# Cross-attention with a routed feed-forward layer: transpositions in pairs, loads on another queue, and other slots for the doubled row pieces

## The chip, the core and the metric

The kernel runs on one core of a Trainium2 chip. The metric is the time of one execution on the device in microseconds (us), as the median of several runs; a smaller number is better. One further execution was profiled, and all rows below come from it.

## The reference

For 4 batches of 256 queries of width 512 and a context of 1601 rows of width 512, in float32:

```
x = x + Attention(layernorm(x), ctx, ctx)      # 32 heads of 16, 8 shared key/value heads
x = x + sum over 2 of 16 experts of w_e * Down_e(silu(Gate_e(h)) * Up_e(h)),  h = layernorm(x)
# Attention: softmax(q k^T / 4) v per head, then the output matrix Wo
```

The result needs float32 accuracy, so the kernel splits an operand into a coarse part ("hi") and the rest ("lo") and forms three products of the parts.

## The kernel before, in words

The program has four stages that each write a list of instructions for each engine: project, attend, mix and experts. There is no scheduler: the order of an engine's instructions is the order in the code, and semaphores join the engines. TensorE (PE) multiplies and transposes, ScalarE (ACT) copies PE's results out and takes exponentials, VectorE (DVE) forms the "lo" parts and the row maxima, GpSimd (POOL) splits weights, and DMA queues are fed by SyncE (SP) and by ACT.

**project** works through 15 jobs (`JOBS`, numbered 0 to 14): twelve of 512 context rows, one of the context's tails, number 3, and two of 512 queries, numbers 5 and 8. A key job makes values in three groups of four matmuls (parts of the v product), then keys in three groups (the k product), then four transpositions of the values. Between these stand eight *hooks*, numbered 0 to 7: hook 0 ahead of the v product, hooks 1 to 3 after its groups, hooks 4 to 6 after the groups of the k product, and hook 7 after the transpositions of the values. What is done at a hook is written in tables: `TILE_HOOK` gives the hooks at which a set of four transpositions (line 383, `turn`) prepares one of four row tiles of the next job; `W_HOOKS` the 22 sets that transpose weights of the experts (line 396, `turn_weights`); `ROW_HOOKS` the 28 early *row steps* of the attention (two matmuls, line 1034, whose row maxima DVE takes with one reduction, line 1192). ACT copies each transposed set (line 519 or 537) and DVE subtracts (line 616). From the third job on, the sets of row tiles use two PSUM banks in turn, so the set for tile t waits until tile t - 2 is subtracted. Row steps share one PSUM buffer, so each waits for the reduction of the one before.

At the start, SP queues two of the four tiles of job 0, the key and value weights, then waits until the rows of job 1 have landed (`tok_loaded[1]`, line 309) and queues raw expert weights 0 and 1, the query weights Wq in two halves, and raw weights 2 and 3. Raw weight 4 waits until POOL has split Wq (`w_ready`, line 272). ACT queues the other two tiles of job 0, the rows of job 1 after its first copy, and after its fourth copy the rows of job 2 and four tiles of x (`load_x`).

**attend** has 32 groups (batch and key head), four to a turn of a loop. A group has 13 *slots* t = 0 to 12, one for each 128 context rows. In a slot, PE does the scores (two matmuls, line 1054), the product of probabilities and values of the slot two before (line 1073), and row steps of a later group: 16 *pairs of pieces* are spread over the 13 slots, so three slots hold two pairs. A pair stands in *place* 0 (ahead of the scores) or place 1 (between scores and value product); `units` (line 784) says which. ACT takes the exponentials of each half of the scores (line 1126), and after those of slot 1 it copies the finished value product of the group before out of its bank (`take_pv`, line 1143); the first value product of the new group, in slot 2, waits for that copy (`pv_free`). A score bank is one of three and waits for the exponential that last read it.

The order in one slot of the loop:

```
rows_of_slot(h, i, t, 0, last)
scores(h, i, t)
rows_of_slot(h, i, t, 1, last)
p_v(h, *divmod(TILES * i + t - BEHIND, TILES))
```

**mix** and **experts** follow and are not touched.

Of the kernel before, what the change touches and what calls it, by code (L numbers as in the profile page):

```python
# [26 lines left out]
P = 128  # L27
# [28 lines left out]
BEHIND = 2  # L56
FIRST_PAIRS = PAIRS * (FIRST_AHEAD + BEHIND) // TILES
# [51 lines left out]
def project(nc, k):  # L109
# [104 lines left out]
    def cols(n):  # L214
# [4 lines left out]
    TILE_HOOK = {0: 0, 1: 1, 3: 2, 5: 3}  # L219
    W_TILES = 3 * FC + 1  # L220
    W_PLACES = [(n, hook) for n in (1, 2, 3, 4, 6, 7) for hook in (2, 4, 6, 7)]
    W_HOOKS = {place: at for at, place in enumerate(W_PLACES[:W_TILES])}
    ROW_PLACES = [(QUERIES[1], m) for m in range(C)] + [(n, hook) for n in range(QUERIES[1] + 1, N_JOBS)
                                                        for hook in (0, 2, 4, 5)]
    SCORE_PLACE = (N_JOBS - 1, 6)
    ROW_HOOKS = {place: step for step, place in enumerate(ROW_PLACES)}
    assert len(ROW_HOOKS) == EARLY and len(W_HOOKS) == W_TILES
# [27 lines left out]
    def tokens(n, j, c):  # L255

        part = slice(P * c, P * (c + 1))
        return x_tok[j][:, part] if n in QUERIES else tok[v_no(n) % 2][0:rows(n), j, part]

# [3 lines left out]
    def sync(sp):  # L263
# [45 lines left out]
        sp.wait_ge(tok_loaded[1], 16)  # L309
# [3 lines left out]
        load_weights(3, k.wq)  # L313
        for n in range(2, RING):
            load_raw(n)
# [53 lines left out]
    def tensor(pe):  # L369
# [38 lines left out]
        def beside(n, hook):  # L408

            if hook in TILE_HOOK:  # L410
                turn(n + 1, TILE_HOOK[hook])
            if (n, hook) in W_HOOKS:
                turn_weights(W_HOOKS[n, hook])
            rows_beside(n, hook)
            if (n, hook) == SCORE_PLACE:
                pe.wait_ge(turn_lo, 4 * N_JOBS)
                k.first_scores(pe)
# [73 lines left out]
    def scalar(act):  # L491
        act.sem_inc(v_free, 1)

        def load(v):

            if v >= len(V_JOBS):
                return
            kind, b, r = JOBS[V_JOBS[v]]
            if kind == "tails":
                src = k.ctx[:, SK - LAST:SK, :].rearrange("b p d -> p b d")  # L500
            else:
                src = k.ctx[b, 4 * P * r:4 * P * (r + 1), :].rearrange("(t p) d -> p t d", p=P)
            nc.scalar.dma_start(tok[v % 2][0:rows(V_JOBS[v]), :, :], src).then_inc(tok_loaded[v % 2], 16)

        def load_x(u):

            for j in range(4):
                nc.scalar.dma_start(x_tok[j][:], x_rows[P * (4 * u + j):P * (4 * u + j + 1), :]
                                    ).then_inc(x_tok_loaded[j], 16)

        def turn(n, j):
# [8 lines left out]
            if j == 3 and n not in QUERIES:  # L520
                load(v_no(n) + 2)
            if j == 3 and n in (0, QUERIES[0]):
# [1244 lines left out]
```

## Time and profile before

| | us |
|---|---|
| median of 3 runs (lowest, highest) | 840.39 (839.42, 844.0) |
| the profiled execution's own time | 835.39 |
| its span, first to last instruction | 833.9 |
| span up to about 164: project | 164 |
| 164 to 655: the loop of attend | 491 |
| 655 to 679: the last slots of attend | 24 |
| 679 to the end: mix and experts | 155 |

The span is 1.49 us below that execution's own time, and that time 5.00 us below the median of the runs. The matmuls' ends in the profile are modelled, so that a group of matmuls can seem to overlap the next; the starts of instructions are what is compared below.

### The profile page before, as it was taken

To read this page: it belongs to the slowest core of one execution; us is meant where nothing else is said; L and a number is where in the kernel's file an instruction comes from. 1 tells how busy PE (TensorE), PEld (TensorE's weight loads), DVE (VectorE), ACT (ScalarE), POOL (GpSimd) and SP (SyncE) were. 2 spreads that over 40 slices of the span, in tenths; PEclk is the share of its full clock that TensorE was granted. 3 is DMA by queue.
4 is the path that set the end of the run, shared out by engine and by line. 5 is a ranking of instruction groups with operands and counts; after the bars stand their busy time and mean duration, and the time that the engine had idled before them with its cause. 6 is when DMAs were issued, how large, how long until landed. Compare 5 with 4: busy or idle time off the path is not lost.

```text
span 833.9 us, 19913 instructions
## 1 busy us (share of the span) xinstructions
PE 816.0 (98%) x6682; PEld 464.8 (56%) x6682; DVE 650.0 (78%) x861; ACT 556.0 (67%) x1031; POOL 111.0 (13%) x271
## 2 busy tenths in 40 slices
PE   8899999999999999999999999999999999999997
PEld 7788777544444444444444444444444458788886
DVE  3346577599999999999999999999999988533434
ACT  4555433388888888888888888888888963211111
POOL 2810100203000200200200200110020312000000
PEclk9999999999999999999999999999999999999999
DMA  8898575152232233223223322322230030000101
GB/s 300 268 327 230 160 199 168 60 138 50 67 87 60 47 90 75 47 64 83 65 61 66 85 61 48 95 57 60 74 77 24 22 128 14 1 0 1 51 0 51
DMA packets 56276, 74.22 MB, mean 89 GB/s; under 512 B 14109, under 2 KB 38173, under 8 KB 56241
## 3 DMA queue, kind: packets, MB, share of 16 engines
q1 hardware_dynamic: 48720, 59.06, 27.4%
q10 hardware_dynamic: 7521, 14.69, 5.5%
q8 instruction: 23, 0.38, 0.2%
q14 instruction: 12, 0.10, 0.1%
HBM read 56.02 MB, written 17.70 MB: 88 GB/s over the span
## 4 chain that ended last, share of the span: by engine, by line
PE 90%; DMA 3%; ACT 2%; issue 2%; POOL 1%; DVE 1%; POOLq 0%; SPq 0%; ACTq 0%
PE psum L1073 28%; PE psum L102 26%; PE psum L1034 17%; PE psum L1054 14%; PE psum L383 2%; DMA wraw<-in_L_xattn_Wq_dram 2%; PE psum L396 1%; POOL vg L843 1%; PE psum L1107 1%; ACT probs L1161 1%; DMA tok<-in_ctx_dram 1%; ACT probs L1126 0%; PE psum L485 0%; PE psum L479 0%; PE psum L1574 0%
## 5 line engine op out<-in xcount | busy, mean ns | idle before, releaser
L1192 DVE TENSOR_REDUCE piece_max<-psum 128x2 f32<-128x804 f32 x512 | 488.5, 989 | 32.9 <-PE psum L1034 31.1
L1126 ACT ACTIVATE probs<-psum 128x512 f32<-128x512 f32 x790 | 429.2, 597 | 62.3 <-PE psum L1054 35.1
L1073 PE MATMUL psum<-probs,vg 128*32 128x256 f32 (+1 forms) x3328 | 264.4, 391 | 5.8 <-POOL vg L843 4.1
L1034 PE MATMUL psum<-ks,qs 48*128 48x402 f32 x1024 | 208.5, 399 | 0.9 <-DVE piece_max L1192 0.9
L1054 PE MATMUL psum<-qs,ks 50*128 50x512 f32 x790 | 177.3, 434 | 0.5 <-ACT probs L1126 0.5
L1034 PEld LDWEIGHTS psum<-ks,qs 48*128 48x128 f32 x1024 | 96.3, 183 | 109.7 <-issue 65.4
L1073 PEld LDWEIGHTS psum<-probs,vg 128*32 128x32 f32 (+1 forms) x3328 | 66.5, 107 | 124.2 <-ACT probs L1126 96.6
L1054 PEld LDWEIGHTS psum<-qs,ks 50*128 50x128 f32 x790 | 84.0, 180 | 65.6 <-ACT probs L1126 65.0
L616 DVE TENSOR_TENSOR tokTlo<-psum,tokThi 128x512 fp32r<-128x512 f32 (+1 forms) x60 | 39.7, 671 | 47.0 <-ACT tokThi L519 46.9
L519 ACT ACTIVATE tokThi<-psum 128x512 fp32r<-128x512 f32 (+1 forms) x60 | 34.5, 587 | 43.8 <-PE psum L383 43.8
L843 POOL COPY vg<-v 128x192 f32 (+1 forms) x64 | 15.2, 268 | 307.5 <-PE psum L1073 307.2
L849 POOL TENSOR_TENSOR tick<-eps 128x1 f32<-128x1 f32 x80 | 19.0, 237 | 190.0 <-DVE neg_max L1174 165.0
L1604 ACT ACTIVATE tanh<-psum 128x512 f32<-128x512 f32 x14 | 8.4, 598 | 50.3 <-PE psum L102 50.3
L102 PE MATMUL psum<-tokThi,whi 128*128 128x512 f32 (+1 forms) x132 | 37.9, 409 | 0.6 <-DVE tokTlo L616 0.5
L1611 ACT ACTIVATE h_hi<-h_full 128x512 fp32r<-128x512 f32 x14 | 8.8, 632 | 43.3 <-DVE h_full L1636 43.3
L102 PE MATMUL psum<-tokThi,wlo 128*128 128x512 f32 (+1 forms) x132 | 37.4, 405 | 0.0
L102 PE MATMUL psum<-tokTlo,whi 128*128 128x512 f32 (+1 forms) x132 | 37.1, 403 | 0.0
L1625 DVE SCALAR_TENSOR_TENSOR gated<-tanh,psum 128x512 f32<-128x512 f32 x14 | 9.6, 686 | 27.7 <-ACT tanh L1604 27.7
L383 PE MATMUL psum<-ident,tok 128*128 128x128 f32 (+1 forms) x208 | 30.4, 275 | 0.0
L635 DVE TENSOR_TENSOR outlo<-psum,outhi 128x512 fp32r<-128x512 f32 (+1 forms) x21 | 14.2, 676 | 19.8 <-ACT outhi L554 19.8
L554 ACT ACTIVATE outhi<-psum 128x512 fp32r<-128x512 f32 (+1 forms) x21 | 12.3, 586 | 24.5 <-PE psum L102 21.2
L383 PEld LDWEIGHTS psum<-ident,tok 128*128 128x128 f32 (+1 forms) x208 | 25.7, 144 | 4.9 <-issue 0.2
(157 smaller groups left out, 734.3 us busy)
## 6 DMA issues: line engine op xcount, KB each, us to landing
ks<-k_parts SPq DMA_DIRECT2D x64, 200.1 KB, 3.8
tok<-in_ctx_dram ACTq DMA_DIRECT2D x11, 1024.0 KB, 6.7
ks<-k_parts SPq DMA_DIRECT2D x64, 100.1 KB, 3.5
qs<-q_parts SPq DMA_DIRECT2D x64, 64.0 KB, 3.1
raw_pv<-pv SPq DMA_DIRECT2D x32, 128.0 KB, 2.6
k_parts<-outhi SPq DMA_DIRECT2D x12, 256.0 KB, 3.5
k_parts<-outlo SPq DMA_DIRECT2D x12, 256.0 KB, 4.0
x_tok<-in_x_dram ACTq DMA_DIRECT2D x8, 256.0 KB, 6.8
```

The source lines that it names most:

```text
L102: mm = pe.matmul(out, lhsT(p, c), rhs(q, c), start=first and i == 0, stop=last and i == len(steps) - 1)
L383: mm = pe.transpose(turn_bank(t)[:, P * c:P * c + np_], tokens(n, j, c), k.ident[0:np_, 0:np_])
L519: nc.scalar.activation(tokT[n % 2][0][:, :, np_ * j:np_ * (j + 1)], src, ACT.Copy).then_inc(turn_hi, 1)
L616: nc.vector.tensor_tensor(lo, src, hi.bitcast(F32), ALU.subtract).then_inc(turn_lo, 1)
L635: nc.vector.tensor_tensor(out[i % 2][1][:, 0:width_], kq_bank[i % 2][:, 0:width_], out[i % 2][0][:, 0:width_].bitcast(F32), ALU.subtract). ...
L843: nc.gpsimd.tensor_copy(vg[i % 2][0:rows, t0:t1, 0:HD], src.rearrange("p o t d -> p (o t) d")).then_inc(v_ready, 1)
L849: nc.gpsimd.tensor_tensor(tick[:, n:n + 1], k.eps[:], k.eps[:], ALU.add)
L1034: mm = pe.matmul(bank[:, half, 0:PIECE], qs[i % FOUR][rows, P * j:P * (j + 1)], ks[i % FOUR][rows, STARTS[piece]:STARTS[piece] + PIECE], s ...
L1054: pe.matmul(score_bank[n % HALVES % 3][0:keys(t), :], ks[i % FOUR][ROWS * half:ROWS * half + SROWS, P * t:P * t + keys(t)], qs[i % FOUR][R ...
L1073: mm = pe.matmul(pv_bank[32 * j:32 * (j + 1), :], vg[i % 2][0:keys(t), t, :], probs[s % FOUR][0:keys(t), S * j:S * (j + 1)], start=t == 0, ...
L1126: nc.scalar.activation(probs[s % FOUR][0:keys(t), HALF * half:HALF * (half + 1)], score_bank[n % HALVES % 3][0:keys(t), :], ACT.Exp, scale ...
L1192: nc.vector.tensor_reduce(both[:, :, step:step + 1], bank[:, :, 0:PIECE], AX.X, ALU.max).then_inc(rows_free, 1)
```

## The change

It does three things.

In project, the sets of four transpositions are joined in pairs. The two first row tiles of the next job are turned at hook 0 and the other two at hook 3, in place of one each at hooks 0, 1, 3 and 5. The weights are turned two sets at a time: at hook 6 of job 1, and at hooks 2 and 6 of jobs 2, 3, 4, 6 and 7, in place of one set each at hooks 2, 4, 6 and 7 from job 1 on. The row steps stand at hooks 1, 3, 5 and 7 (1, 3, 4 and 5 in the last job) in place of 0, 2, 4 and 5, and within a hook they come ahead of the transpositions and no longer behind them.

At the start, SP queues the rows of job 1 itself, right behind the key and value weights, and no longer waits for them; it also queues the first four tiles of x, behind Wq.

In the loop, `PHASE` moves the sequence of pairs. By `units`, the doubled slots are t = 0, 4 and 9 before and t = 2, 7 and 11 after. The place changes too: single pairs stand in place 1 in slots 1, 2, 5, 6 and 10 and in place 0 in slots 3, 7, 8, 11 and 12 before; in place 0 in slots 1, 5, 6, 9 and 10 and in place 1 in slots 0, 3, 4, 8 and 12 after.

```diff
+PHASE = 4
-    TILE_HOOK = {0: 0, 1: 1, 3: 2, 5: 3}
+    TILE_HOOK = {0: (0, 1), 3: (2, 3)}
-    W_PLACES = [(n, hook) for n in (1, 2, 3, 4, 6, 7) for hook in (2, 4, 6, 7)]
-    W_HOOKS = {place: at for at, place in enumerate(W_PLACES[:W_TILES])}
+    W_PLACES = [(1, 6)] + [(n, hook) for n in (2, 3, 4, 6, 7) for hook in (2, 6)]
+    W_HOOKS = {place: (2 * at, 2 * at + 1) for at, place in enumerate(W_PLACES)}
     ROW_PLACES = [(QUERIES[1], m) for m in range(C)] + [(n, hook) for n in range(QUERIES[1] + 1, N_JOBS)
-                                                        for hook in (0, 2, 4, 5)]
+                                                        for hook in ((1, 3, 5, 7) if n < N_JOBS - 1 else (1, 3, 4, 5))]
...
+    def load(queue, v):
+
+        if v >= len(V_JOBS):
+            return
+        kind, b, r = JOBS[V_JOBS[v]]
+        if kind == "tails":
+            src = k.ctx[:, SK - LAST:SK, :].rearrange("b p d -> p b d")
+        else:
+            src = k.ctx[b, 4 * P * r:4 * P * (r + 1), :].rearrange("(t p) d -> p t d", p=P)
+        queue.dma_start(tok[v % 2][0:rows(V_JOBS[v]), :, :], src).then_inc(tok_loaded[v % 2], 16)
+
+    def load_x(queue, u):
+
+        for j in range(4):
+            queue.dma_start(x_tok[j][:], x_rows[P * (4 * u + j):P * (4 * u + j + 1), :]).then_inc(x_tok_loaded[j], 16)
...
         load_weights(0, k.wv, D + P)
         load_weights(1, k.wk, D)
-        sp.wait_ge(tok_loaded[1], 16)
+        load(nc.sync, 1)
         load_raw(0)
         load_raw(1)
         load_weights(2, k.wq)
         load_weights(3, k.wq)
+        load_x(nc.sync, 0)
         for n in range(2, RING):
             load_raw(n)
...
         def beside(n, hook):                       # of PE
 
-            if hook in TILE_HOOK:
-                turn(n + 1, TILE_HOOK[hook])
-            if (n, hook) in W_HOOKS:
-                turn_weights(W_HOOKS[n, hook])
             rows_beside(n, hook)
+            for j in TILE_HOOK.get(hook, ()):
+                turn(n + 1, j)
+            for at in W_HOOKS.get((n, hook), ()):
+                turn_weights(at)
...
             if j == 3 and n not in QUERIES:
-                load(v_no(n) + 2)
-            if j == 3 and n in (0, QUERIES[0]):
-                load_x(0 if n == 0 else 1)
+                load(nc.scalar, v_no(n) + 2)
+            if j == 3 and n == QUERIES[0]:
+                load_x(nc.scalar, 1)
...
         turn(0, 0)
-        act.wait_ge(first_loaded[1], 16)
-        load(1)
...
     def units(part, place):
 
-        at = PLACES * part + place
-        return range(PAIRS * at // (PLACES * TILES), PAIRS * (at + 1) // (PLACES * TILES))
+        at = PLACES * part + place + PHASE
+        return range(PAIRS * at // (PLACES * TILES) - PAIRS * PHASE // (PLACES * TILES),
+                     PAIRS * (at + 1) // (PLACES * TILES) - PAIRS * PHASE // (PLACES * TILES))
```

ACT and DVE follow PE's order at each hook in the same way.

## Rows read from the trace of the kernel before

**Rows 1.** Windows: busy us of PE, PEld, DVE, ACT, POOL; clock; DMA share, GB/s.

```profile
0.00:164.00 164.00, 156.89 (x865) 122.45 (x865) 89.91 (x140) 73.96 (x138) 31.82 (x43) 1.00 0.71 215
164.00:655.00 491.00, 485.81 (x4868) 210.39 (x4871) 463.28 (x549) 429.30 (x813) 63.51 (x214) 1.00 0.30 69
```

**Rows 2.** Timeline of PE, start of project: start, length, instruction, [idle before, releaser].

```profile
17.78 1.20 PE L102 MATMUL psum<-tokThi,whi 128*128 128x512 f32 x4 [0.54 <-DVE tokTlo L616]
...
26.64 0.66 PE L396 MATMUL psum<-ident,raw 128*128 128x128 f32 x4 [0.81 <-DMA raw<-in_L_ffn_g_dram]
...
32.47 0.66 PE L396 MATMUL psum<-ident,raw 128*128 128x128 f32 x4 [1.84 <-DMA raw<-in_L_ffn_g_dram]
```

**Rows 3.** Chain of waits, first 60 us: start, length, what.

```profile
6.27 4.92 DMA tok<-in_ctx_dram
...
12.57 13.52 DMA wraw<-in_L_xattn_Wq_dram
```

**Rows 4.** Timeline of PE in project: product groups, transpositions and row steps.

```profile
61.63 1.03 PE L383 MATMUL psum<-ident,tok 128*128 128x128 f32 x8
62.42 1.17 PE L102 MATMUL psum<-tokThi,whi 128*128 128x512 f32 x4
...
65.25 0.60 PE L383 MATMUL psum<-ident,tok 128*128 128x128 f32 x4
...
101.71 0.45 PE L1034 MATMUL psum<-ks,qs 48*128 48x402 f32 x2
102.09 0.66 PE L383 MATMUL psum<-ident,tok 128*128 128x128 f32 x4
103.25 0.45 PE L1034 MATMUL psum<-ks,qs 48*128 48x402 f32 x2 [0.51 <-DVE piece_max L1192]
103.63 1.19 PE L102 MATMUL psum<-tokThi,whi 128*128 128x512 f32 x4
...
105.02 1.18 PE L102 MATMUL psum<-tokTlo,whi 128*128 128x512 f32 x4
106.13 0.45 PE L1034 MATMUL psum<-ks,qs 48*128 48x402 f32 x2
...
110.40 0.60 PE L383 MATMUL psum<-ident,tok 128*128 128x128 f32 x4
110.93 0.44 PE L1034 MATMUL psum<-ks,qs 48*128 48x402 f32 x2
...
113.70 0.50 PE L102 MATMUL psum<-tokThi,whi 128*128 128x512 f32 x1
...
153.59 0.45 PE L1034 MATMUL psum<-ks,qs 48*128 48x402 f32 x2 [0.37 <-DVE piece_max L1192]
```

**Rows 5.** Timeline of PE in the loop: the value products of single slots.

```profile
179.66 0.64 PE L1073 MATMUL psum<-probs,vg 65*32 65x256 f32 x8
...
181.09 0.64 PE L1073 MATMUL psum<-probs,vg 128*32 128x256 f32 x8 [0.17 <-ACT pv L1143]
...
182.27 0.64 PE L1073 MATMUL psum<-probs,vg 128*32 128x256 f32 x8
...
183.64 0.64 PE L1073 MATMUL psum<-probs,vg 128*32 128x256 f32 x8
...
224.53 0.64 PE L1073 MATMUL psum<-probs,vg 128*32 128x256 f32 x8
```

**Rows 6.** Timeline of ACT in the loop: first exponential of two slots.

```profile
179.58 0.60 ACT L1126 ACTIVATE probs<-psum 128x512 f32<-128x512 f32 x1
...
224.63 0.60 ACT L1126 ACTIVATE probs<-psum 128x512 f32<-128x512 f32 x1 [0.28 <-PE psum L1054]
```

**Rows 7.** DMA: one window, and two answers on the tile raw (SP's issues; two landings).

```profile
14.00:16.00 2.00, 2.00 (x14) 1.64 (x13) 1.48 (x3) 0.91 (x2) 0.00 (x0) 1.00 1.05 407
...
L281 SPq DMA_DIRECT2D raw<-in_L_ffn_g_dram x7: 328/432/2280, 11.2 to 30.5; - x7
...
DMA to landing us min/median/max: 6.6/7.1/7.6
```

More of the change, by code:

```diff
@@ L218, in project @@
     WARM = 8
-    TILE_HOOK = {0: 0, 1: 1, 3: 2, 5: 3}
+    TILE_HOOK = {0: (0, 1), 3: (2, 3)}
     W_TILES = 3 * FC + 1
-    W_PLACES = [(n, hook) for n in (1, 2, 3, 4, 6, 7) for hook in (2, 4, 6, 7)]
-    W_HOOKS = {place: at for at, place in enumerate(W_PLACES[:W_TILES])}
+    W_PLACES = [(1, 6)] + [(n, hook) for n in (2, 3, 4, 6, 7) for hook in (2, 6)]
+    W_HOOKS = {place: (2 * at, 2 * at + 1) for at, place in enumerate(W_PLACES)}
     ROW_PLACES = [(QUERIES[1], m) for m in range(C)] + [(n, hook) for n in range(QUERIES[1] + 1, N_JOBS)
-                                                        for hook in (0, 2, 4, 5)]
+                                                        for hook in ((1, 3, 5, 7) if n < N_JOBS - 1 else (1, 3, 4, 5))]
     SCORE_PLACE = (N_JOBS - 1, 6)
     ROW_HOOKS = {place: step for step, place in enumerate(ROW_PLACES)}
-    assert len(ROW_HOOKS) == EARLY and len(W_HOOKS) == W_TILES
+    assert len(ROW_HOOKS) == EARLY and 2 * len(W_HOOKS) == W_TILES
     NORM_PLACES = (((2, 2), (2, 4), (2, 6), (3, 1), (3, 3), (3, 5)), ((6, 0), (6, 2), (6, 4), (6, 5), (6, 6), (6, 7)))
@@ L492, in scalar @@
         act.sem_inc(v_free, 1)
[L494 to L509, printed above, removed]
         def turn(n, j):
@@ L539, in beside @@
         def beside(n, hook):
-            if hook in TILE_HOOK:
-                turn(n + 1, TILE_HOOK[hook])
-            if (n, hook) in W_HOOKS:
-                copy_weights(W_HOOKS[n, hook])
+            for j in TILE_HOOK.get(hook, ()):
+                turn(n + 1, j)
+            for at in W_HOOKS.get((n, hook), ()):
+                copy_weights(at)
             u, part = NORM_HOOKS.get((n, hook), (None, None))
@@ L618, in beside @@
         def beside(n, hook):
-            if hook in TILE_HOOK:
-                turn(n + 1, TILE_HOOK[hook])
-            if W_HOOKS.get((n, hook)) == 3 * FC:
+            if (n, hook) in ROW_HOOKS:
+                k.early_step_dve(dve, ROW_HOOKS[n, hook])
+            for j in TILE_HOOK.get(hook, ()):
+                turn(n + 1, j)
+            if 3 * FC in W_HOOKS.get((n, hook), ()):
                 dve.wait_ge(w_copied, W_TILES)
@@ L626, in beside @@
                                         ).then_inc(gate_lo, 1)
-            if (n, hook) in ROW_HOOKS:
-                k.early_step_dve(dve, ROW_HOOKS[n, hook])
             if (n, hook) in NORM_HOOKS:
```

## The prediction

> **What bounds the kernel now.** I read the windows by stage first. PE is busy 157 of 164 us in project and 486 of 491 us in the loop; DVE (463) and ACT (429) are below it there [rows 1]. So PE sets the end in both stages that the change touches, and time can come only from PE's waits or from its cost of going from one kind of instruction to another. In the loop the other two engines have little room, though.
>
> Next I went through PE's timeline at the start of project. Three waits stand out: 0.54 us for the last subtraction of job 1's tiles, then 0.81 and 1.84 us for raw expert weights [rows 2]. The chain of waits says why the weights are late. SP sits until job 1's rows, issued at 6.27, land at 11.19; only then does it queue Wq, whose second half is issued at 12.57 and lands 13.52 us later [rows 3]. Raw weights 2 and 3 stand behind it in the queue, and raw weight 4 behind POOL's split of it.
>
> Then I read the later jobs, where row steps are mixed in, and there compared starts with starts, since modelled ends hide part of each wait [rows 4]. Last, the loop: for each slot the distance between value products, and where ACT's exponentials stand beside them [rows 5, 6].
>
> **Part one, the waits at the start.** The reader is to see that the 0.54 falls because job 1's last tile is now turned at hook 3, one product group and one set earlier. The 0.81 and 1.84 fall because raw weights 2 and 3 are now wanted in job 2 and not in job 1, number 4 at job 2's hook 6 and not at its hook 2, and because Wq is issued without SP's wait. Sum 0.54 + 0.81 + 1.84 = 3.2. A group of four matmuls lasts 1.17 by its modelled end, yet three of them take (65.25 - 62.42) / 3 = 0.94 each [rows 4]; the two waits that follow a group are therefore 0.2 longer than they look. Gain 3.6 us; at least 3.2.
>
> The reordering can give some of it back. SP now issues job 1's rows (1.0 MB), raw 0 and 1 (0.5), Wq (1.0), x (1.0), raw 2 and 3 (0.5) one after another, while job 2's rows (1.0) are still issued by ACT after its fourth copy. PE wants them at the set ahead of the product at 17.78, that is at 17.78 - 0.54 - 0.79 = 16.4 [rows 2, 4]. Two raw tiles of 0.25 MB each landed 6.6 and 7.6 us after SP issued them [rows 7], though 0.5 MB at the 407 GB/s of that time [rows 7] is 1.2 us: they stood behind what ACT had issued earlier. If job 2's rows likewise stand behind all that SP has issued, 3.0 + 1.0 = 4.0 MB follow job 1's rows. Those were issued at 6.27 and landed at 11.19 before [rows 3]; issued some 3 us earlier they land at about 8 (an estimate). At 407 GB/s the 4.0 MB need 9.8 us, to 18: a wait of 1.5. At 0.31 (half way to the stage's mean of 215 in [rows 1]) 12.9 us, to 21: a wait of 4.5. If they share the engines at once, there is none. An issue on SP took 0.33 to 2.28 us, 0.43 in the middle [rows 7]; the long ones mean that SP may not have put all of it in front. I take 0.5, between none and the lower of the two; bounds 0 and 4.5.
>
> Of this the Trainium skill, in "DMA: Bandwidth & Descriptors", section "Queues, rings and completion order", says that an engine takes turns between the queue rows that have work, packet by packet. The landing of the raw tiles [rows 7] looks more like order of issue. By the page the wait would be 0 and the forecast 0.5 lower.
>
> **Part two, pairs of sets.** A set alone with one product group behind it costs 105.02 - 103.63 = 1.39 [rows 4]. Two sets together cost 62.42 - 61.63 = 0.79, and a group among groups 0.94, so two of each cost 2.67 and not 2.78. Each set that gives up a gap of its own saves at most 0.11; the row just used follows a row step and is a little high, so perhaps a third of that. Three sets in each of six jobs (1 to 4, 6, 7): between 0 and 2.0 us, I take 0.6. The copies on ACT and the subtractions now come two at a time; they lie beside the following groups. The set for tile t waits for tile t - 2, so a pair at hook 0 waits for the pair of hook 3, which has the whole k product (three groups, 2.8 us) as cover; without that cover it costs the old 0.54 again.
>
> **Part three, row steps.** A job with row steps takes 113.70 - 103.63 = 10.07 [rows 4]. After the change its gaps hold: R, nothing, R and two sets, nothing, R, and at the end value sets, R and two sets. From the rows: a group that ends at a row step 1.11 (105.02 to 106.13), three of them 3.33; a group followed by a group 0.94, two: 1.88; the sixth between 0.94 and 1.11; a row step to a group 0.38 (103.25 to 103.63), two: 0.76; a row step to a set 0.38 (101.71 to 102.09), two: 0.76; a pair of sets to a group 0.79, two: 1.58; value sets to a row step 0.53 (110.40 to 110.93). Sum 9.78 to 9.95, a gain of 0.12 to 0.29 a job; I take 0.2, over five jobs 1.0. Most comes from the order: a row step behind a set starts 0.53 after it, a set behind a row step 0.38.
>
> Twice a row step waited for DVE, 0.51 at the end of job 8 and 0.37 at the end of job 13 [rows 4], because two row steps, or a subtraction and a row step, came close together. With steps at hooks 1, 3, 5, 7 at least one group and one set lie between two of them. The first wait was 103.25 - 102.09 - 0.53 = 0.63 by starts; with the same 0.1 on the second, 1.1 us go. The last job then holds four steps in place of three, but the one in front of it is gone; that evens out.
>
> **Part four, the slots of the loop.** A single slot takes 182.27 - 181.09 = 1.18, a doubled one 183.64 - 182.27 = 1.37, so a pair costs 0.19; slot 2 takes 181.09 - 179.66 = 1.43 [rows 5]: 0.25 of waiting for ACT's copy of the finished product. It happens in 30 groups. Putting a second pair into slot 2, ahead of the waiting product, looks like filling that gap. But slot 1's pair moves from place 1 to place 0, ahead of the scores. With place 1 the first exponential starts 0.08 before that slot's value product (179.58, 179.66); with place 0 it starts 0.10 behind it (224.63, 224.53) [rows 5, 6]. The copy stands behind both exponentials on ACT, so it shifts by the same 0.18, and the first value product can come 1.43 + 0.18 = 1.61 after the last. The doubled slot's own work is 1.37: a wait of 0.24 in place of 0.25. The gain is 0.01 x 30 = 0.3 us. Both ends: none, or 0.19 x 30 = 5.7 if the copy doesn't shift. At a turn's end, PE's scores wait for an exponential in the same way, and there too both move together.
>
> **Sum.** 3.6 - 0.5 + 0.6 + 1.0 + 1.1 + 0.3 = 6.1 us. The profiled execution took 835.39, so 829.3; the runs' median is 5.0 above it, so 840.4 - 6.1 = 834.3.
>
> **The rivals.**
> - *The gap in slot 2 is filled.* For it: PE's order puts the pair ahead of the waiting product. Against: the shift of 0.18. Then 834.3 - 5.4 = 828.9.
> - *Job 2's rows come last in the queues.* For it: the order of the landings in [rows 7]. Against: SP's long issues. With 4.5 in place of 0.5: 838.3, within half a per cent of before.
> - *DVE falls behind in slot 7 (slower).* That slot is now doubled, and the transposition of the maxima stands between its reductions; DVE is 94% busy in the loop [rows 1]. If one row step a group then waits as at 103.25 (0.51), 30 groups cost 15: 849.6. It makes the kernel slower from 6.1 / 30 = 0.20 a group on. Against: before, too, a doubled slot was followed by close single ones (slots 4 and 5, 9 and 10), and no such wait shows between the value products read.
> - *The clock falls.* At the end of a job 20 transpositions now follow one another (two weight sets, the values, two row sets), where there were 16. In all windows the granted clock is 1.00, the 2.4 GHz level [rows 1, 7]. At the lower level one v product (2.83) would take twice that; at six job ends 17 us: 851. The Trainium skill, "TensorE: Matmul & The Clock Gate", section "Part 4: PE-mode transpose", says that transpositions do not count as PE work for the clock in the way matmuls do. The trace shows no fall behind its 16.
>
> **The numbers.** Forecast 0.54, gap filled 0.10, rows last 0.19, DVE late 0.09, clock 0.03, else 0.05. The forecast's own range is 831 to 837.5. With the second and third rival, 828 to 839. Half a per cent, 4.2 us, is about what a measurement tells from no change, so faster means below 836.2: most of the forecast, the filled gap and a quarter of the third, 0.65; same 0.25; slower 0.10.
>
> **What would show it.** Right: no wait for raw weights; first loop scores some 6 us earlier; jobs 9 to 12 near 9.9; slot 2 at 1.6 and slots 4 and 9 at 1.18. Wrong: a wait for job 2's rows near 16.5; slot 2 at 1.4; a slot after 7 above 1.2; a clock below 1.00.

## The result, and the profile after

The changed kernel takes 826.74 us (median of 4 runs, 826.44 to 827.28), the kernel before 839.9 (4 runs beside them, 835.32 to 844.0): a ratio of 0.9854, 95% interval 0.9812 to 0.9895. The forecast was 834.3 with 828 to 839, so it is faster, as said, and by more than the stated range allowed. The profiled execution took 826.6 us, its span is 824.9; before it was 835.39 and 833.9. The two spans differ by 9.0 us, where the sum of the prediction said 6.1, and the two medians by 13.2. Both distances have to be explained, and they have different causes.

Windows by stage of the changed kernel, with the columns of [rows 1]. Project ends 6 us earlier, the loop's window is 3 us shorter, and the clock is at 1.00, the 2.4 GHz level, in both:

```profile
0.00:158.00 158.00, 154.42 (x867) 121.70 (x867) 88.53 (x140) 71.66 (x138) 31.57 (x43) 1.00 0.72 223
158.00:646.00 488.00, 483.14 (x4866) 209.27 (x4863) 465.23 (x549) 428.71 (x812) 63.48 (x214) 1.00 0.29 69
```

The next lines are PE's timeline at the start of project, to be read against [rows 2]. The 0.54 and the two waits for raw weights are gone: both pairs of raw weights are turned without idle time. In their place PE waits 0.30 for job 2's rows:

```profile
15.33 0.60 PE L497 MATMUL psum<-ident,vT 128*128 128x128 f32 x4
16.23 1.09 PE L401 MATMUL psum<-ident,tok 128*128 128x128 f32 x8 [0.30 <-DMA tok<-in_ctx_dram]
...
23.54 1.03 PE L414 MATMUL psum<-ident,raw 128*128 128x128 f32 x8
...
27.52 1.03 PE L414 MATMUL psum<-ident,raw 128*128 128x128 f32 x8
```

The same timeline around the row steps, to be read against [rows 4]. Job 8 now ends without the wait of 0.51 for DVE: a row step and the pair of sets behind it lead straight to the next product. But in the last job the first row step behind a group waits for DVE, so the wait at 153.59 in [rows 4] has moved and has not gone:

```profile
96.84 0.45 PE L1034 MATMUL psum<-ks,qs 48*128 48x402 f32 x2
97.21 1.09 PE L401 MATMUL psum<-ident,tok 128*128 128x128 f32 x8
98.06 1.17 PE L103 MATMUL psum<-tokThi,whi 128*128 128x512 f32 x4
...
146.96 1.19 PE L103 MATMUL psum<-tokThi,whi 128*128 128x512 f32 x4
148.54 0.45 PE L1034 MATMUL psum<-ks,qs 48*128 48x402 f32 x2 [0.38 <-DVE piece_max L1192]
```

The same timeline in the loop, from slot 12 of one group to slot 2 of the next, to be read against [rows 5]. Subtracting the starts of the value products (L1073) gives the slots: slot 12 takes 187.23 - 186.10 = 1.13, slots 0 and 1 take 1.18 and 1.17, and slot 2, now with two pairs, 191.19 - 189.58 = 1.61:

```profile
186.10 0.64 PE L1073 MATMUL psum<-probs,vg 128*32 128x256 f32 x8
186.67 0.45 PE L1054 MATMUL psum<-qs,ks 50*65 50x512 f32 x2
186.95 0.35 PE L1034 MATMUL psum<-ks,qs 48*128 48x402 f32 x2
187.23 0.64 PE L1073 MATMUL psum<-probs,vg 128*32 128x256 f32 x8
...
188.41 0.64 PE L1073 MATMUL psum<-probs,vg 128*32 128x256 f32 x8
...
189.58 0.64 PE L1073 MATMUL psum<-probs,vg 65*32 65x256 f32 x8
190.15 0.45 PE L1034 MATMUL psum<-ks,qs 48*128 48x402 f32 x2
190.44 0.40 PE L1054 MATMUL psum<-qs,ks 50*128 50x512 f32 x2
190.68 0.35 PE L1034 MATMUL psum<-ks,qs 48*128 48x402 f32 x2
191.19 0.64 PE L1073 MATMUL psum<-probs,vg 128*32 128x256 f32 x8 [0.16 <-ACT pv L1143]
```

Where the 9.0 us came from, by starts in PE's timeline of the two profiles:

| stretch | before | after | difference |
|---|---|---|---|
| span's start to first product | 8.84 | 7.87 | -0.97 |
| from there to job 2's value sets | 29.30 | 25.64 | -3.66 |
| jobs 3 and 4 | 16.64 | 16.28 | -0.36 |
| jobs 5 (queries) and 6 | 22.32 | 22.46 | +0.14 |
| jobs 7, 8 (queries) and 9 | 35.24 | 34.03 | -1.21 |
| jobs 10 to 13 | 40.28 | 39.78 | -0.50 |
| last job, to the loop's first value product | 12.26 | 12.86 | +0.60 |
| 30 groups of the loop | 489.94 | 487.49 | -2.45 |
| last two groups and tail | 179.06 | 178.46 | -0.60 |

The stretches do not hold quite the same work. Counted in the two timelines, the stretch to job 2's value sets holds six sets of weights after and seven before, and jobs 7 to 9 hold one more; jobs 7 to 9 hold seven row steps and not eight, and the last job five and not four. By [rows 4] a set of weights costs about 0.4 (two with a group behind them 0.79) and a row step between two groups 1.11 + 0.38 - 0.94 = 0.55.

Over 28 groups the mean of a group fell from 16.340 to 16.258. A pair still costs 0.19 wherever it stands: slots 4, 9 and 0 lose 0.189, 0.189 and 0.193 on average, slots 7, 11 and 2 gain 0.182, 0.187 and 0.186. The largest part of what is left is slot 12, 1.185 before and 1.132 after.

### The profile page after: what moved, and what is told of

Read it like the earlier page. It is cut to its first block, busy times and chain, and to the rows that moved or that the text cites. A ratio compares the mean times of both kernels' runs of the same rounds, so it can differ in the third digit from the quotient of the medians.

```text
span 824.9 us, 19913 instructions
## 1 busy us (share of the span) xinstructions
PE 811.0 (98%) x6682; PEld 462.9 (56%) x6682; DVE 650.7 (79%) x861; ACT 553.7 (67%) x1031; POOL 110.7 (13%) x271
## 4 chain that ended last, share of the span: by engine, by line
PE 90%; ACT 3%; issue 3%; DMA 1%; DVE 1%; ACTq 0%; POOL 0%; POOLq 0%
PE psum L103 26%; PE psum L1073 26%; PE psum L1034 16%; PE psum L1054 15%; PE psum L401 3%; ACT pv L1143 1%; DMA tok<-in_ctx_dram 1%; PE psum L414 1%; ACT probs L1126 1%; PE psum L1107 1%; ACT probs L1161 1%; PE psum L497 1%; PE psum L503 0%; PE psum L1574 0%; PE psum L461 0%
## 5 line engine op out<-in xcount | busy, mean ns | idle before, releaser
L1073 PE MATMUL psum<-probs,vg 128*32 128x256 f32 (+1 forms) x3328 | 264.4, 391 | 5.6 <-ACT pv L1143 5.0
L1054 PE MATMUL psum<-qs,ks 50*128 50x512 f32 x790 | 175.5, 429 | 0.0
L1073 PEld LDWEIGHTS psum<-probs,vg 128*32 128x32 f32 (+1 forms) x3328 | 66.5, 107 | 123.2 <-ACT probs L1126 98.5
L615 DVE TENSOR_TENSOR tokTlo<-psum,tokThi 128x512 fp32r<-128x512 f32 (+1 forms) x60 | 37.6, 667 | 22.4 <-ACT tokThi L520 22.3
L520 ACT ACTIVATE tokThi<-psum 128x512 fp32r<-128x512 f32 (+1 forms) x60 | 32.0, 587 | 29.8 <-PE psum L401 29.7
L1636 DVE TENSOR_TENSOR h_full<-psum,gated_up 128x512 f32<-128x512 f32 x14 | 9.7, 692 | 22.7 <-PE psum L1574 22.7
L401 PE MATMUL psum<-ident,tok 128*128 128x128 f32 (+1 forms) x208 | 27.1, 272 | 0.4 <-DMA tok<-in_ctx_dram 0.3
```

What stands on the lines that cost most here:

```text
L401: mm = pe.transpose(turn_bank(t)[:, P * c:P * c + np_], tokens(n, j, c), k.ident[0:np_, 0:np_])
L520: nc.scalar.activation(tokT[n % 2][0][:, :, np_ * j:np_ * (j + 1)], src, ACT.Copy).then_inc(turn_hi, 1)
L615: nc.vector.tensor_tensor(lo, src, hi.bitcast(F32), ALU.subtract).then_inc(turn_lo, 1)
L1054: pe.matmul(score_bank[n % HALVES % 3][0:keys(t), :], ks[i % FOUR][ROWS * half:ROWS * half + SROWS, P * t:P * t + keys(t)], qs[i % FOUR][R ...
L1073: mm = pe.matmul(pv_bank[32 * j:32 * (j + 1), :], vg[i % 2][0:keys(t), t, :], probs[s % FOUR][0:keys(t), S * j:S * (j + 1)], start=t == 0, ...
```

## The experiments

With all these kernels the kernel before ran 79 times in all (833.1 to 855.81, median 836.86). Its executions differ from each other by more than most of these changes are worth, for a reason that the experiments show; so each profile was also read by the starts of its instructions.

**The loop alone.** Before, with the new places of the pairs:

```diff
+PHASE = 4
...
-        at = PLACES * part + place
-        return range(PAIRS * at // (PLACES * TILES), PAIRS * (at + 1) // (PLACES * TILES))
+        at = PLACES * part + place + PHASE
+        return range(PAIRS * at // (PLACES * TILES) - PAIRS * PHASE // (PLACES * TILES),
+                     PAIRS * (at + 1) // (PLACES * TILES) - PAIRS * PHASE // (PLACES * TILES))
```

> The kernel before with the new places of the pairs in the loop alone; the projection is as before. Theory A (the copy of the finished product shifts with the exponentials, so that the pair in slot 2 does not fill the gap, and only small change is left): against before's profiled span 833.9, the span falls by the 2.5 us that the loop gave in the changed kernel (0.08 a group) and some 0.4 in the last slots, to about 831; slot 2 is at 1.61, slots 4 and 9 at 1.18, slot 12 at 1.13. Theory B (the loop's gain comes from the projection's changed end, that is, from another phase of the engines at the loop's entry): no gain, 834. Theory C on the scatter of the runs before (835 to 844): if the scatter arises in the loop, the runs of this kernel stand close together; if it arises in the projection, they scatter by some 8 us as before's do.

Measured: 832.6 (12 runs, 831.25 to 835.27) against 836.13 (26 runs, 833.1 to 855.81), ratio 0.9946 (0.9919 to 0.9973). The slots are those of the changed kernel (1.61, 1.18, 1.13), a later group takes 16.14. The first group takes 19.09, though. The windows of PE (busy, clock, DMA share, GB/s) say why: behind a short wait at the loop's start the granted clock falls to half, the 1.2 GHz level, for some 7 us, and single slots take 2.05 to 2.07 in place of 1.18:

```profile
162.00:164.00 2.00, 1.68 (x9) 1.00 0.29 108
164.00:166.00 2.00, 2.00 (x13) 0.64 0.42 155
166.00:168.00 2.00, 2.00 (x14) 0.50 0.30 80
168.00:170.00 2.00, 2.00 (x14) 0.50 0.82 171
```

PE's timeline there:

```profile
163.20 0.45 PE L1036 MATMUL psum<-ks,qs 48*128 48x402 f32 x2 [0.32 <-issue]
...
164.49 1.07 PE L1075 MATMUL psum<-probs,vg 128*32 128x256 f32 x8
...
166.54 1.08 PE L1075 MATMUL psum<-probs,vg 128*32 128x256 f32 x8
```

Without those 19.09 - 16.14 = 2.95 us the span of 833.8 would be 830.9, as theory A said. Where the scatter arises isn't settled by these runs: it is smaller than before's, not absent.

**The projection alone.** The changed kernel with `PHASE = 0`.

> The changed kernel with the loop's pairs put back to slots 4, 8, 12 of a group (PHASE 0), so the projection's part alone. Theory A: first loop scores at 155.5 as in the changed kernel (161.5 before), the loop as before (16.34 a group), span about 827.9. Theory B (projection and loop interact): the loop keeps 16.26 a group and the span stays at 825. Theory C on the scatter: if the waits at the start of the projection make the runs of before differ, these runs lie within 1 us; if the loop does, they scatter by some 8 us.

Measured: 832.68 (9 runs, 829.37 to 849.0), ratio 0.9926 (0.9895 to 0.9956). The loop's groups take 16.16 to 16.25, and 16.65 to 16.69 at a turn's end, as before, so the loop doesn't profit from the projection. The profiled execution has the clock's fall too: first group 20.60, 4.4 too long, so 828.7 without it. Theory A holds; the scatter is as wide as before's, so the waits that the projection lost are not its main cause.

**The pair of slot 1 behind its scores.**

```diff
+        if part == (1 + FIRST_AHEAD) % TILES:
+            place = 1 - place
```

> The changed kernel with one thing moved in the loop: the single pair of slot 1 is put behind that slot's scores (place 1) and not ahead of them, so that the exponentials of slot 1 and the copy behind them are not shifted, while slot 2 keeps its two pairs. Theory A (the gap in slot 2 was not filled because slot 1's pair moved ahead of the scores): slot 2 takes 1.43 and not 1.61, 0.18 a group over 30 groups or 5.4 us less, span about 819.5. Rival (the wait follows from ACT's own backlog, or from DVE, wherever PE issues the pair): slot 2 stays at 1.6 or slot 1 takes over what slot 2 loses; span within 1 us of 825.

Measured: 826.39 (6 runs, 824.51 to 832.45), slot 2 at 1.54 on average over 28 groups, 0.07 less and not 0.18. PE's weight loads, PE and ACT of this kernel, slot 2:

```profile
208.74 0.19 PEld L1036 LDWEIGHTS psum<-ks,qs 48*128 48x128 f32 x2 [0.29 <-DVE piece_max L1194]
```

```profile
207.58 0.64 PE L1075 MATMUL psum<-probs,vg 65*32 65x256 f32 x8
...
209.12 0.64 PE L1075 MATMUL psum<-probs,vg 128*32 128x256 f32 x8
```

```profile
208.47 0.39 ACT L1145 ACTIVATE pv<-psum 128x256 f32<-128x256 f32 x1
```

ACT's copy ends at 208.86. In the changed kernel the copy was this one:

```profile
190.66 0.39 ACT L1143 ACTIVATE pv<-psum 128x256 f32<-128x256 f32 x1
```

There the value product came 0.14 behind the copy's end (190.66 + 0.39, 191.19), which gives 209.00 here. It comes at 209.12, because the second pair of slot 2 had to wait for the reduction of slot 1's pair, which is now issued later. So the copy was the last wait in the changed kernel, and here DVE ends 0.1 later. Both theories missed the size.

**The loads alone.** Before, with job 1's rows and x issued by SP:

```diff
-        sp.wait_ge(tok_loaded[1], 16)
+        load(nc.sync, 1)
...
+        load_x(nc.sync, 0)
...
-        act.wait_ge(first_loaded[1], 16)
-        load(1)
```

> The kernel before with the loads alone reordered: job 1's rows and x are issued by SP without a wait, ACT issues neither; hooks and loop as before. Theory A (SP's wait made Wq and the raw weights late): the waits of 0.81 and 1.84 for raw weights shrink to nothing or nearly so, 2 to 2.7 us, the 0.54 for the subtraction stays, and the first product starts up to 1 us earlier since ACT issues nothing between its copies; span about 830.5. Rival (the raw weights are late because they are wanted too early, whatever the queue does): the two waits stay above 1 us in sum, span 832 to 834. On the scatter: if SP's wait or the order of the loads causes it, these runs lie within 1 to 2 us; otherwise some 8 us.

Measured: 832.16 (12 runs, 831.25 to 850.9), ratio 0.9943 (0.9918 to 0.9969), span 831.0. Both waits for raw weights are gone, and 1.14 is waited for job 2's rows. The first product came at 9.04, not earlier. Theory A holds for the weights, not for the first product. Ten of the 12 runs lie between 831.25 and 832.74, the others at 834.51 and 850.9. That is nearly the narrow scatter which the expectation tied to SP's wait; but with three long runs in nine the projection alone, which has the same loads, did not repeat it.

**The hooks alone.** The changed kernel's hooks with before's loads and before's loop.

> The changed kernel's hooks (pairs of sets, later raw weights, row steps at 1, 3, 5, 7) with before's loads (SP waits for job 1's rows, ACT issues job 1's rows and x) and before's loop. Theory A (waits 2.7 to 3.2 of raw weights fall by the later places alone, the 0.54 by the hook): the first loop scores come at 156 to 156.5 against 161.5 before, so nearly the whole gain of the projection comes from the hooks, and the loads give 0.5 or less. Rival (the gain at the start is that of the loads): a wait of 0.5 or more for raw weights stays and the first loop scores come at 158 or later. In the middle jobs 9.97 a job in both.

Measured: 838.8 (10 runs, 835.43 to 848.07), ratio 1.0036 (0.9992 to 1.008): no gain. Theory A fell. PE's timeline and one window show why:

```profile
35.52 1.11 PE L413 MATMUL psum<-ident,raw 128*128 128x128 f32 x4 [3.22 <-DMA raw<-in_L_ffn_g_dram]
37.38 1.12 PE L413 MATMUL psum<-ident,raw 128*128 128x128 f32 x4 [0.74 <-DMA raw<-in_L_ffn_g_dram]
```

```profile
36.00:38.00 2.00, 1.26 (x6) 0.50 0.98 377
```

Raw weight 4 is wanted later, but with SP's old wait it is later still (issued at 30.49; in the changed kernel at 24.03), and the clock falls behind the long wait. The hooks gain only with the loads.

**The row steps put back.** The changed kernel with the row steps at their old hooks and behind the sets.

```diff
-                                                        for hook in ((1, 3, 5, 7) if n < N_JOBS - 1 else (1, 3, 4, 5))]
+                                                        for hook in (0, 2, 4, 5)]
...
-            rows_beside(n, hook)
             for j in TILE_HOOK.get(hook, ()):
                 turn(n + 1, j)
             for at in W_HOOKS.get((n, hook), ()):
                 turn_weights(at)
+            rows_beside(n, hook)
```

> The changed kernel with the row steps of the projection back at hooks 0, 2, 4, 5 and behind the sets, as before; pairs of sets, loads and loop as changed. It measures the row steps alone, from the query product of job 8 to the first loop scores: 73.40 in the changed kernel (82.15 to 155.55), 74.53 before (86.97 to 161.50). Theory F (the row steps gave what lies between, and the DVE wait only moved from the end of job 13 to the start of the last job): 74.0 to 74.6 here. Rival (the pairs of sets gave it, and the place of the row steps nothing): 73.4 to 73.6 here.

Measured: 828.35 (one run). From the query product at 82.04 to the first loop scores at 157.41 are 75.37: more than either theory said, and 1.97 more than the changed kernel's 73.40. With pairs of sets, row steps at the old places wait for DVE at the ends of the jobs (0.16 at 142.63 in its trace), and a job takes 10.39. So beside pairs the moved row steps are worth about 2 us, and pairs beside row steps at the old places cost 75.37 - 74.53 = 0.8.

**The clock's falls: the changed kernel again, PE's gap filled, the gap made longer.** The first has no edit; the second is before with five matmuls of the identity in PE's gap; the third is the changed kernel with two small copies on ACT ahead of the loop's first exponential.

```diff
         pe.wait_ge(vg_ones, 2)
+        for _ in range(5):
+            pe.matmul(row_bank[0][:, 0, 0:P], k.ident[:], k.ident[:], start=True, stop=True)
```

```diff
+        stall = sem("stall")
+        for i in range(2):
+            nc.scalar.activation(pv[i][:, 0:P], k.ident[:], ACT.Copy).then_inc(stall, 1)
+        act.wait_ge(stall, 2)
         exponential(0, 0, 1)
```

> The changed kernel once more, without an edit, beside runs of before on the same chip. Theory D (the scatter of before's runs is the granted clock falling to 0.50 for some 7 us behind PE's wait at the loop's entry, in a part of the executions; the changed kernel has the same wait there, so it is as liable): among these runs some lie 3 us or more above the lowest, as with before, and the lowest are near 826. Rival (the change itself removes the falls): all runs within 1 us of 826.7. For the start of the projection: the first product came at 7.87 in the one profile of the changed kernel and at 8.62 to 9.07 in five other profiles, two of them with the same loads; if that 1 us is chance and not the change, it is at 8.6 or later here.

> The kernel before with five more matmuls of the identity (128 columns each) that write an unused bank on PE between the last job's scores and the loop, where PE waits 0.52 for the first exponentials. Theory D: PE has no gap there, the clock does not fall behind it, so the runs of 840 and more vanish: all within 1 us or so of the lowest, near 835, median 835 to 835.5 where before's is 836 to 840. Rival (the falls have another cause than this gap, such as the change from one kind of matmul to the other): runs of 838 to 855 stay, in about half.

> The changed kernel with two more small copies on ACT (128 columns each, and a wait for them) ahead of the loop's first exponential, so that PE waits longer at the loop's entry, by an estimated 0.5 to 0.8 us. Theory D: the longer gap makes the clock fall in most executions; the granted clock is 0.50 for some 7 us behind the gap and the time is 826.7 + 0.7 + 3 to 4.4, about 831. Rival (the gap has nothing to do with it): 827.4 in all runs, clock 1.00 behind the gap.

Measured: the changed kernel again 826.77, 827.12, 827.7, 828.04 and 832.44. With the gap filled before takes 835.52 (11 runs, 833.23 to 838.2), beside 833.93 to 854.17 (27 runs) without; the long runs vanish, though the rest still spread over 5 us where theory D wanted about 1. With the longer gap the changed kernel takes 833.01 (10 runs, 827.39 to 837.08), nine of the ten at 830.15 or more, eight of them with a mean granted clock of 0.996 or less. Windows of PE in that kernel:

```profile
160.00:162.00 2.00, 1.37 (x6) 0.82 0.70 262
162.00:164.00 2.00, 2.00 (x15) 0.50 0.00 0
```

Of the 79 runs of before 27 lie above 838.6. Were the filled kernel as liable, 11 runs without one would come 1 time in 100 ((52/79)^11). The mean granted clock, which is on record for 75 of the 79, says the same: it is 0.994 or less in 27 of them, and 0.997 or more in all 11 filled ones. Theory D holds: the gap at the loop's entry brings these falls, and the changed kernel has them too. In the profile of the changed kernel again the start was early once more, 7.91.

Whether the changed kernel is as liable is another question. The gap itself is not the same, PE's timeline before and after:

```profile
163.77 0.99 PE L1054 MATMUL psum<-qs,ks 50*128 50x512 f32 x2 [0.52 <-ACT probs L1126]
```

```profile
157.59 0.45 PE L1034 MATMUL psum<-ks,qs 48*128 48x402 f32 x2 [0.29 <-issue]
```

With the new places a pair of pieces stands in the gap, which cuts it in two. In the kernels with the new places and no edit at the loop's entry, 4 of 36 executions have a mean clock of 0.994 or less, against before's 27 of 75. This was not an experiment of its own, so it is a sign and no proof that the change makes the falls rarer.

**Slot 12: the pair swapped, then the weights widened.** The first is before with slot 12's pair behind its scores, by an edit like that of slot 1. The second is the changed kernel with the last tile's scores from 128 columns; these are in part other keys, so that kernel computes another result and only its times are of use.

```diff
-            pe.matmul(score_bank[n % HALVES % 3][0:keys(t), :],
-                      ks[i % FOUR][ROWS * half:ROWS * half + SROWS, P * t:P * t + keys(t)],
+            at = min(P * t, SK - P)
+            pe.matmul(score_bank[n % HALVES % 3][0:P, :],
+                      ks[i % FOUR][ROWS * half:ROWS * half + SROWS, at:at + P],
```

> The kernel before with the single pair of slot 12 put behind that slot's scores (place 1) and not ahead of them; nothing else. In the changed kernel slot 12 took 1.13 and not 1.185, which the prediction didn't foresee. Theory E (the first instruction behind a value product shows its weight load: 0.130 for the last tile's scores, which have 65 columns, and 0.183 for a pair's or another tile's 128; when the scores come second their load lies under the pair's matmuls): slot 12 falls to 1.13 here too, 0.053 x 30 = 1.6 us of span. Rival (slot 12 is short in the changed kernel because it follows the doubled slot 11, whose products leave ACT ahead): slot 12 stays at 1.18 to 1.19 here. Slots 4, 9, 0 and 2 as before in both.

> The changed kernel with the scores of the last tile of keys computed from 128 columns of keys (the last 128, so the scores are those of other keys and the output changes) in place of its 65; the same number of matmuls, of the same 512 columns out. Theory E (slot 12 is 0.053 shorter than a single slot because its scores come first behind the value product and their weights load in 0.130 and not 0.183): slot 12 goes from 1.13 back to 1.18 to 1.19, and the load of its scores' weights from 0.130 to 0.183. Rival (slot 12 is short because of what ACT or DVE has left over from the doubled slot 11): slot 12 stays at 1.13.

Measured, the swap: one run, 851.9, span 850.4. Slot 12 takes 1.31 and slot 0 takes 1.54: the pair now stands so close to slot 0's two that slot 0's second pair waits for DVE. So the swap tells nothing of slot 12's weight loads. But this execution is one of the long ones, and its windows show where its time went, into the same fall, lasting to about 187:

```profile
168.00:176.00 8.00, 8.00 (x50) 0.50 0.47 103
176.00:182.00 6.00, 6.00 (x42) 0.50 0.03 7
```

The same profile has a second, shorter fall at the start of project, behind the wait for a raw weight that stands in [rows 2] with 1.84. PE's timeline and one window:

```profile
32.55 0.66 PE L396 MATMUL psum<-ident,raw 128*128 128x128 f32 x4 [2.36 <-DMA raw<-in_L_ffn_g_dram]
```

```profile
34.00:36.00 2.00, 2.00 (x9) 0.50 1.04 396
```

Behind the same wait of 2.28 in the profile of before with the gap filled, the clock stayed at 1.00. The change removes these waits, so it also removes an occasion for falls; how much of before's scatter that is, no run shows.

The wide tail: one run, 834.43, with the fall at the loop's entry (first group 22.03). Slot 12 goes back to 1.188. Weight loads of slot 12, first of the changed kernel, then of the wide tail:

```profile
186.66 0.13 PEld L1054 LDWEIGHTS psum<-qs,ks 50*65 50x65 f32 x2 [0.41 <-ACT probs L1126]
```

```profile
193.18 0.18 PEld L1055 LDWEIGHTS psum<-qs,ks 50*128 50x128 f32 x2 [0.41 <-ACT probs L1127]
```

Theory E holds: 65 columns load in 0.130 and 128 in 0.183, and slot 12 grows by the same 0.05 when its first load does. In the changed kernel the scores come first in slot 12 and their load stands behind the value product; before, the pair came first, with its 128 columns.

**The first query job's sets.** The changed kernel, sets issued as two, one, one, none behind the four products.

```diff
+    def SETS(n):
+        return ((0, 1), (2,), (3,), ()) if n == QUERIES[0] else ((0,), (1, 2), (3,), ())
...
-                for j in ((0,), (1, 2), (3,), ())[m]:
+                for j in SETS(n)[m]:
```

> The changed kernel with the sets of tiles in the first query job issued as two, one, one and none behind its four products, where they were one, two, one and none; nothing else. Theory H (in that job ACT's copy of the second product waits for the store of job 4's keys to land, and the copies of the pair of sets stand behind it, so that PE waits for the third product's set: 0.17, 0.53 and 1.7 in three profiles of these hooks, none before): the third group of the third product is followed by its set without a wait, about 0.91 from start to start, whatever the store takes; the job takes 9.6 or so from its first product on. Rival (PE waits for something else, such as DVE): the 0.2 to 1.7 stays at the same place or moves to the next set.

Measured: 826.33 (one run), span 824.6. PE's timeline shows the third product's last group and its set. They start 0.92 apart, where the changed kernel had 1.09, 1.44 in its second profile, and 2.62 in the kernel with slot 1's pair moved:

```profile
58.84 1.08 PE L103 MATMUL psum<-tokThi,wlo 128*128 128x512 f32 x4
59.76 0.60 PE L405 MATMUL psum<-ident,tok 128*128 128x128 f32 x4
```

Theory H fits, in one run; the projection alone had 0.91 there without this edit, so the wait comes and goes. ACT's row in the changed kernel names the store that its copy waits for:

```profile
58.01 0.60 ACT L555 ACTIVATE outhi<-psum 128x512 fp32r<-128x512 f32 x1 [3.71 <-DMA k_parts<-outlo]
```

**DVE copies the finished product, then with PE's gap filled.** The changed kernel with the copy in the loop made by DVE, behind the reduction of slot 1's pair, as a reduction over one element; then the same with the five matmuls.

```diff
-                if t == BEHIND - 1:
-                    take_pv(h, i - 1)
...
+        def take_pv(h, i):
+            dve.wait_ge(pv_done, TILES * (FOUR * h + i + 1))
+            dve.wait_ge(pv_moved[i % 2], MOVES * (2 * h + i // 2 + 1))
+            nc.vector.tensor_reduce(pv[i % 2][:], pv_bank.rearrange("p (n o) -> p n o", o=1), AX.X, ALU.max
+                                    ).then_inc(pv_free, 1)
...
+                if t == BEHIND - 1:
+                    take_pv(h, i - 1)
```

> The changed kernel with the copy of the finished product in the loop made by DVE, behind the reduction of slot 1's pair, and not by ACT behind both exponentials of slot 1 (the last two groups keep ACT). Theory G (slot 2 waits for nothing but ACT's copy): slot 2 falls from 1.61 to 1.37 or 1.45, 0.16 to 0.24 a group or 5 to 7 us over 29 groups, span about 819. Rival (DVE has no room: the copy of some 0.4 waits for the product in front of the next reductions, and the pairs behind it come late): slot 2 or the slots behind it lengthen by 0.1 to 0.4 a group; the span stays at 825 or rises up to 835.

> The version with DVE's copy, and five matmuls of the identity on PE at the loop's entry as in the filled kernel before. Theory D (the clock falls behind PE's gap there): all runs between 820 and 823, where the version without them had 825.8 and 827.4 among six; the undisturbed time rises by some 0.3. Rival (falls come elsewhere too): one run in three still above 825.

Measured: 821.37 (6 runs, 820.09 to 827.44), ratio to before 0.9825 (0.9771 to 0.9879), span 819.5; with the gap filled 821.86 (6 runs, 821.3 to 823.0), ratio 0.9818 (0.9781 to 0.9854). Slot 2 takes 1.377 on average, a doubled slot's own work; slot 3 takes 1.29 to 1.33 once in four groups, behind a turn's end, and about 1.19 in the others. DVE and PE of the first of the two:

```profile
191.08 0.41 DVE L1205 TENSOR_REDUCE pv<-psum 128x256 f32<-128x256 f32 x1
```

```profile
190.29 0.64 PE L1073 MATMUL psum<-probs,vg 65*32 65x256 f32 x8
...
191.66 0.64 PE L1073 MATMUL psum<-probs,vg 128*32 128x256 f32 x8
```

Theory G holds, and this is the fastest version. With the gap filled no run is like those at 825.77 and 827.44, though six runs alone would not prove it; the filling costs 0.56 at the loop's entry (3.49 from the last value sets to the first value product, 2.93 without).

## Why the prediction was too high

The miss in medians, 834.3 - 826.74 = 7.6, has two parts: 4.9 from the last step and 2.7 from the sum.

- **The step that failed most: "the runs' median is 5.0 above it, so 840.4 - 6.1".** It carried the distance between before's profiled execution and its median over as if it belonged to every version of the kernel. It is 0.1 in the changed kernel. What lifted three of before's four runs is shown for its kind, not for those three, which left no trace: the granted clock falls to 0.50 behind PE's gap at the loop's entry, for some 7 to 20 us, in about a third of before's executions. Five of the 14 profiles without a filled gap show it, one of them with the gap made longer; their first groups are 3 to 8.5 us too long. One of the changed kernel's nine runs has it (clock 0.992, 832.44). The forecast had no term for it, and whether the change makes it rarer is open: the pair in the gap and the waits gone from the start speak for it. The 52 runs of before below 838.6 have a median of 835.5, the eight others of the changed kernel one of 827.0: without the falls the change is worth about 8.5 us, or 1.0%.
- **Part one, right in size.** 3.6 less 0.5 was forecast; the stretch to job 2's value sets gave 3.66, pairs included, and about 3.3 without the set of weights that left it. The reason given was only half right: "wanted in job 2 and not in job 1" alone gives nothing, as the hooks alone showed; SP's missing wait does it. The wait for job 2's rows, taken as 0.5, is 0.30 in the changed kernel and anything from none to 1.32 in the profiles with the changed loads, within the bounds. The rows landed at 16.19, ahead of Wq (16.97 and 18.48), though ACT issued them at 6.97 and SP issued Wq at 4.43: the order was not that of the issues, so the argument from [rows 7] fell, and with it the rival of 4.5. The Trainium skill, "DMA: Bandwidth & Descriptors", section "Queues, rings and completion order", says that a DMA engine takes turns between the queues that have work for it; these landings agree with it, though the wait is not the 0 that the prediction drew from the Trainium skill.
- **The first product, not foreseen: luck.** It came 0.97 earlier. In 16 profiles it lies between 7.72 and 9.15: 7.87 to 9.15 in eleven with the changed loads, 7.72 to 9.07 in five with before's. So it scatters as much without the change.
- **Part two, about right where it can be seen.** Jobs 3, 4 and 6 are three of its six jobs, 0.3 of its 0.6; jobs 3 to 6 gave 0.22. In the first query job up to 1.7 is lost again (0.17 in the changed kernel's profile) to a wait that the forecast didn't look for: ACT's copy stands behind a store that before landed just early enough (ACT waited 3.23 there too, and PE nothing).
- **Part three, half.** Of 1.0 + 1.1 some 1.1 was kept: 1.21 in jobs 7 to 9 (the 0.63 with it), 0.50 in jobs 10 to 13, and 0.60 lost in the last job, which is the row step that moved there. The step that failed is "1.1 us go": the first wait for DVE went, the second did not (0.37 at 153.59 before, 0.38 at 148.54 after). The forecast wanted "at least one group and one set" between two row steps; the last job has no next job's tiles to turn, so only one group stands between the steps at 146.59 and 148.54. A job with row steps takes 9.92 to 9.97, at or just above the upper end of the 9.78 to 9.95 forecast, so the four jobs 10 to 13 gave 0.50 and not 0.8.
- **Part four: the mechanism right, the size wrong.** Slot 2 takes 1.61, as worked out, and the filled gap did not come. But the term 0.01 x 30 left out slot 12. 0.053 x 30 = 1.6 of the loop's 2.45 come from its scores standing first. The two load times were in the trace of before (0.130 and 0.183 as least and middle of the scores' loads). The Trainium skill, "TensorE: Matmul & The Clock Gate", section "LDWEIGHTS (loading the stationary operand)", puts a load in ns at its columns divided by 1.2; by it (128 - 65) / 1.2 = 53 ns, an estimate. The trace agrees with this difference, while each load takes some 0.076 us more in it than by the Trainium skill. The rest, 0.03 a group, is spread over slots by less than 0.02 each, and its cause is open. In the last two groups and the tail, 0.60 came where nothing was forecast; 0.38 of it lie in the last group but one (12.87 before, 12.49 after), which holds one pair less, worth 0.19. That pair now stands in PE's gap at the loop's entry, where it costs nothing (from the last value sets to the first value product 2.95 before, 2.93 after).
- **The rivals.** DVE was not late in slot 7 (1.368, slot 8 1.188). The clock did not fall behind the 20 transpositions in any profile; it fell at other places, behind PE's waits. The gap in slot 2 could be filled, but not by where the pair stands: with slot 1's pair moved a second wait, for DVE's reduction, ended 0.1 behind the first.

So the sum comes out: 6.1 + 0.97 (start) + 2.75 (loop and last slots) - 0.81 (parts one to three) - 0.2 (outside the span) = 8.8, the distance of the two profiled executions.

## What to carry to other kernels

Before a median is carried over, ask what makes the runs of one kernel differ. Here a gap of PE of half a microsecond at the start of a stage cost its own length many times over through the clock in a third of the runs, and five idle matmuls closed it. When two instructions change places, count the weight load of the one that now comes first, by its columns. When a wait is removed, look for the wait that ends just in front of it on another engine: it is what the gain will stop at. And when work moves between jobs, count it in each stretch before comparing stretches.

## What was not expected of the hardware

- The granted clock fell to 0.50 behind gaps of PE of 0.3 to 0.5 us at the loop's entry in some executions and not in others, at the same instructions, and came back some 7 to 20 us later, PE being busy all that time. At the start of project it fell behind waits of 2.36 us (the swap in slot 12) and 3.22 us (the hooks alone), and not behind one of 2.28 us.
- Where the scores stand first behind the value product, 63 columns of weights less shortened their load and the slot by the same 0.053 us.
- DVE reads 256 columns of a bank and writes them in 0.41 us between reductions of 0.99, and only one slot in four groups became longer by it, by 0.1; ACT took 0.39 for the same copy.
